# GpSimd's order of stages in a pipelined attention turn, with one added wait

## The edit

Only GpSimd's list of stages is changed, and a wait is added to the gather stage. The same stages and the same instructions run in each turn. The scatters and gathers stand at other places, and gather 3 (with the four behind it in the same list) waits until a semaphore says that the transposed normed rows (`xn_t`) of the sequence two before the gathered one have been written by ScalarE. In this list that is `nxt`, since the gathered one is `next`.

```diff
             ORDER["pool"] = (
-                ("cur", "sel", 8), ("nxt", "hold", 1), ("nxt", "hold", 2), ("nxt", "hold", 3), ("cur", "sel", 10), ("cur", "sel", 11),
-                ("old", "scatter", 4), ("cur", "sel", 12), ("cur", "sel", 13), ("next", "gather", 0), ("next", "gather", 1),
-                ("next", "gather", 2), ("old", "scatter", 5), ("old", "scatter", 6), ("old", "scatter", 7), ("cur", "sel", 15),
-                ("prev", "residual", 0), ("cur", "sel", 16), ("cur", "sel", 17), ("next", "gather", 3), ("prev", "residual", 1),
-                ("cur", "sel", 18), ("prev", "residual", 2), ("prev", "residual", 3), ("nxt", "sel", 0), ("far", "qk3", 0),
-                ("far", "qk3", 1), ("past", "scatter", 0), ("far", "qk3", 2), ("far", "qk3", 3), ("nxt", "sel", 1), ("nxt", "sel", 2),
-                ("nxt", "sel", 3), ("next", "gather", 4), ("cur", "mix", 0), ("cur", "mix", 1), ("next", "gather", 5), ("nxt", "sel", 5),
-                ("nxt", "sel", 6), ("cur", "mix", 2), ("next", "gather", 6), ("next", "gather", 7), ("cur", "mix", 3), ("nxt", "sel", 7),
-                ("past", "scatter", 1), ("far", "hold", 0), ("past", "scatter", 2), ("past", "scatter", 3),
+                ("cur", "sel", 8), ("old", "scatter", 3), ("old", "scatter", 4), ("nxt", "hold", 1), ("old", "scatter", 5),
+                ("old", "scatter", 6), ("nxt", "hold", 2), ("nxt", "hold", 3), ("cur", "sel", 10), ("cur", "sel", 11),
+                ("cur", "sel", 12), ("cur", "sel", 13), ("cur", "sel", 15), ("prev", "residual", 0), ("cur", "sel", 16),
+                ("cur", "sel", 17), ("prev", "residual", 1), ("old", "scatter", 7), ("next", "gather", 0), ("next", "gather", 1),
+                ("cur", "sel", 18), ("next", "gather", 2), ("prev", "residual", 2), ("prev", "residual", 3), ("next", "gather", 3),
+                ("next", "gather", 4), ("nxt", "sel", 0), ("next", "gather", 5), ("far", "qk3", 0), ("next", "gather", 6),
+                ("far", "qk3", 1), ("next", "gather", 7), ("far", "qk3", 2), ("past", "scatter", 0), ("far", "qk3", 3),
+                ("nxt", "sel", 1), ("nxt", "sel", 2), ("nxt", "sel", 3), ("cur", "mix", 0), ("cur", "mix", 1), ("nxt", "sel", 5),
+                ("nxt", "sel", 6), ("cur", "mix", 2), ("past", "scatter", 1), ("past", "scatter", 2), ("cur", "mix", 3),
+                ("nxt", "sel", 7), ("far", "hold", 0),
             )
...
                                 need(pool, la_t_ready, s)
                                 pool.tensor_copy(id_cur[:, :], ids[:, bass.ts(s, QB)]).then_inc(id_ready, 1)
                                 pool.wait_ge(id_ready, s + 1)
+                            if arg == 3:
+                                need(pool, xn_t_done, KT * (s - 1))
                             q = arg // 2
```

## What the kernel has to compute

```python
h = emb_weight[x] + (lora_A[:, x].T @ lora_B.T) * 2.0            # rows gathered by token
n = layernorm(h)
q, k, v = split(n @ Wqkv + bqkv)                                 # 16 heads of width 16
local  = softmax(where(|i - j| <= 64, q @ k.T / 4, -inf)) @ v
globl  = softmax(q @ k[:64].T / 4) @ v[:64]
gate   = sigmoid(n @ Wg + bg)
h = h + ((1 - gate) * local + gate * globl) @ Wout + bout
n = layernorm(h)
# router: top 2 of 8 experts with limited capacity, each token-expert pair gets a slot
h = h + n + sum over the 2 experts of weight * (silu(n @ w1[e]) @ w2[e])
```

## The kernel as it stood

| what | value |
|---|---|
| median of 3 runs | 3941.16 us |
| the profiled execution | 3950.34 us, span 3948.5 us |
| mean granted clock of TensorE | 0.935 of full speed |
| busy, share of the span: TensorE, VectorE, ScalarE, GpSimd | 90%, 58%, 50%, 58% |
| one of GpSimd's attention turns | 1066.29 to 1134.58 us |
| 500 to 1800 us (attention), TensorE busy | 1175.75 of 1300 us |
| the same, line 740's waits for GpSimd's selects | 10.6 us, 24 waits |
| the same, one scatter, LoRA gather, embedding gather on GpSimd, mean | 997, 986, 972 ns |
| 2700 to 3948 us (experts), TensorE busy | 1205.49 of 1248 us |

### One profiled run, no edit

The page is one execution under the profiler, slowest core; times in us unless marked ns, Lnnn a source line. Parts: engine busy times, 40 slices in busy tenths (PEclk is TensorE's granted clock), DMA queues, the critical chain, the costliest instruction groups (busy, mean ns, idle before and its releaser), DMA issues. The chain is left out here.

```text
span 3948.5 us, 119187 instructions
## 1 busy us (share of the span) xinstructions
PE 3538.7 (90%) x47729; PEld 2865.2 (73%) x47730; DVE 2286.5 (58%) x5585; ACT 1990.2 (50%) x3119; POOL 2303.7 (58%) x2659
## 2 busy tenths in 40 slices
PE   2799898989999898889899839999999998999998
PEld 1455565656566566656566539999999998999998
DVE  4577777777778777677877534343434343344333
ACT  0466566656556565556666514343434444344343
POOL 2466767767677667667776634444444444444443
PEclk8799989999989898999999859999999999999999
DMA  5444444444454445444444223232323233322222
GB/s 113 141 152 134 144 130 144 134 142 133 142 134 148 125 140 137 125 140 133 143 139 139 73 75 68 50 67 44 70 49 66 48 68 65 48 49 45 45 44 40
DMA packets 240810, 397.78 MB, mean 101 GB/s; under 512 B 34692, under 2 KB 148820, under 8 KB 240244
## 3 DMA queue, kind: packets, MB, share of 16 engines
q1 hardware_dynamic: 167908, 299.07, 25.4%
q0 software_dynamic: 70512, 91.16, 13.6%
q10 hardware_dynamic: 1952, 1.31, 0.2%
HBM read 198.55 MB, written 192.88 MB: 99 GB/s over the span
## 5 line engine op out<-in xcount | busy, mean ns | idle before, releaser
L1332 POOL DMA_INDIRECT out_y<-out_t,tok_out x264 | 425.2, 1611 | 765.3 <-DMA out_y<-out_t,tok_out 410.9
L1478 ACT ACTIVATE act<-psS 128x512 f32<-128x512 f32 x528 | 316.5, 600 | 906.9 <-PE psS L1406 906.9
L1540 DVE TENSOR_TENSOR h_lo<-act,h_hi 128x512 fp32r<-128x512 f32 x528 | 367.6, 696 | 585.1 <-ACT h_hi L1479 585.1
L864 ACT ACTIVATE pl<-psS 128x896 f32<-128x896 f32 x512 | 468.5, 915 | 299.8 <-PE psS L712 293.5
L1441 PE MATMUL psO<-w_hi,h_hi 128*128 128x256 f32 x2112 | 598.5, 283 | 0.0
L1441 PE MATMUL psO<-w_lo,h_hi 128*128 128x256 f32 x2112 | 588.7, 279 | 0.0
L1441 PE MATMUL psO<-w_hi,h_lo 128*128 128x256 f32 x2112 | 587.6, 278 | 0.0
L541 POOL TENSOR_SCALAR_AFFINE_SELECT pl<-pl 128x512 f32<-128x512 f32 x512 | 334.4, 653 | 403.6 <-ACT pl L864 402.2
L1406 PE MATMUL psS<-xg_hi,w_hi 128*128 128x256 f32 x1984 | 551.7, 278 | 0.0
L1406 PE MATMUL psS<-xg_hi,w_lo 128*128 128x256 f32 x1984 | 551.5, 278 | 0.0
L1406 PE MATMUL psS<-xg_lo,w_hi 128*128 128x256 f32 x1984 | 551.3, 278 | 0.0
(11 more groups left out here) (230 smaller groups left out, 7953.2 us busy)
## 6 DMA issues: line engine op xcount, KB each, us to landing
qk_scr<-qk SPq DMA_DIRECT2D x64, 768.0 KB
Q<-qk_scr SPq DMA_DIRECT2D x128, 384.0 KB, 4.5
K<-qk_scr SPq DMA_DIRECT2D x128, 384.0 KB, 5.3
qk_scr<-qk SPq DMA_DIRECT2D x64, 512.0 KB
qk_scr<-qk SPq DMA_DIRECT2D x64, 256.0 KB
h_rows<-held SPq DMA_DIRECT2D x32, 512.0 KB
hb<-h_rows SPq DMA_DIRECT2D x32, 512.0 KB
out_y<-h SPq DMA_DIRECT2D x32, 512.0 KB
```

The source lines that it names most:

```text
L864: act.activation(pl[:, v, half, :, lo:hi], psS[:, 0:2, lo:hi], ACT.Exp, scale=SCALE).then_inc(exp_done, 1)
L1332: pool.indirect_dma_start(out=y[:, :], in_=out_t[:, tile.out, s, :], in_offset=None, out_offset=bass.IndirectOffsetOnAxis(ap=tok_out[:, ti ...
L1478: act.activation(act32[:, b, :, 0:cols], src, ACT.Silu)
L1540: dve.tensor_tensor(h_lo[:, 2 * b:2 * b + 2, 0:cols], act32[:, b, :, 0:cols], h_hi[:, 2 * b:2 * b + 2, 0:cols].bitcast(F32), ALU.subtract) ...
```

## Forecast, written ahead of the run

The prediction took TensorE to set the pace in the 32 attention turns. From 3941 us it added 31 for delayed selects and took off 17 for moved scatters: about 3955 us, range 3900 to 3995.

## Timing with the edit

The kernel now needs 1.5% more time.

The changed kernel took 4002.69 us (median of 8 runs, 3997.53 to 4013.22) against 3942.68 us of the kernel before (10 runs): a ratio of 1.0149, with a 95% interval of 1.013 to 1.0169. It is slower by about 60 us. The profiled execution took 3989.62 us, span 3987.7 us; that of the kernel before took 3950.34 us, so the two profiles lie 39 us apart and not 60.

What follows compares the result with a forecast made beforehand.

Steps and rivals of the forecast that it cites:

- TensorE sets the pace, and only what makes it wait can move the end: 32 attention turns: TensorE busy 1175.75 of 1300 us; only late probability-times-values matmuls or a late VectorE mix move the end.
- The added wait is idle: Gather stage: the transposed rows waited for belong to a turn whose TensorE stage is over when GpSimd gets there.
- Scatters moved away from select 8 give back up to 17 us: Two scatters ahead of select 8 move into a 2.72 us pause: at most about 0.56 us a turn, 17 over 31.
- Three gathers beside the qk3 subtractions delay selects 1 to 3 by 3.1 us, so the first matmul of probabilities times values waits, and 1.0 us a turn passes on: After GpSimd's long pause: selects end some 3.1 us later, first values matmul starts about 1.3 later; 31 us over 31 turns.
- VectorE has little queued, so no more than 1.0 us passes on: At the transposes feeding VectorE's mix: VectorE busy 2.93 of 3 us with little queued, so 1.0 us a turn counted.
- If the shifted waits keep the clock at 1.00 where it had been 0.50, the time ends at 3900 us: After TensorE's 2.10 us wait: half of six slow microseconds returns in perhaps half the turns; faster by over 0.5%: chance 0.26.

Runs made afterwards that it cites:

- The early part: GpSimd's list from select 8 to the last residual; changed alone, with the rest as in the kernel before, it measured 3959.37 us, ratio 1.0067.
- the late part put back alone: Changed kernel with GpSimd's list from select 0 of the next sequence on as before the change; 3959.37 us, ratio 1.0067 to the kernel before.

## Looking back

### Why the prediction was wrong

The prediction, 3955 us with a range of 3900 to 3995, lay on the slower side, but the change cost 60 us (3942.68 to 4002.69), and it cost them on another path than the one that was summed. That the direction came out is luck in so far.

**The main cause.** In the changed order one small cast of VectorE each turn (m_cut, which cuts the row maxima to bfloat16, 0.11 us of work) arrives while GpSimd's last qk3 subtraction runs, with six selects close behind it. It takes 3.9 us instead of 0.4. The next max stage, whose result TensorE needs, stands behind it in VectorE's list. With nothing moved, but GpSimd made to wait for its own select three times a turn, the cast took 0.91 us and the kernel 3929.45 us, 73 us less by the medians, the same as before the change (ratio 0.9991, 0.9966 to 1.0016). The same waits in the kernel before made it slower (3959.09 us), and such waits at the other long run of GpSimd left the time at 3996.92 us, though they shortened another held-up VectorE instruction from 4.11 to 1.10 us. So it is this one hold-up, and neither the waits as such nor VectorE's lost time in general. Taking the hold-up away does not bring the old course back, though: TensorE's wait for VectorE's qk_rest, which the change had also brought, stays at 31.3 us in 500 to 1800 us, and a clock of 0.936 against 0.923 before the change makes up for it. Moving three gathers took that other wait away and gave back 22 us at most (3980.50 us).

**Point by point.**

- "TensorE sets the pace, and only what makes it wait can move the end": right as far as it goes. TensorE's idle time per turn rose from 6.55 to 7.50 us.
- "The added wait is idle": the trace bears it out. From 500 to 1800 us no gather is listed as waiting for ScalarE's transposed rows, and the gathers' longest listed waits are 0.3 us. The wait was not removed alone, but the kernel with GpSimd's waits for its own selects kept it and lost nothing.
- "Scatters moved away from select 8 give back up to 17 us": the waits meant did go, from 10.6 to 1.5 us in 500 to 1800 us. Of the 10.6 only 3.9 were waits of the matmuls themselves; 6.7 were of their weight loads. What their going was worth at the end was not isolated.
- "Three gathers beside the qk3 subtractions delay selects 1 to 3 by 3.1 us, so the first matmul of probabilities times values waits, and 1.0 us a turn passes on": this is the step that failed. Select 1 did start later, 10.79 us behind select 0 instead of 8.17. But the values matmul did not wait for it: it started at 1040.59 us, and select 1 had ended at 1038.24. TensorE itself had come late. What moved the end was the cast, held up for 3.9 us behind the subtraction and the selects.
- "VectorE has little queued, so no more than 1.0 us passes on": this took VectorE's instructions as fixed in length. They were not: 132 us more for the same 5585 instructions. The rows of before had the warning. A coef product of 32 elements a partition took 1.08 us there, and its mean in 500 to 1800 us was 1009 ns against 0.18 us at best.
- "If the shifted waits keep the clock at 1.00 where it had been 0.50, the time ends at 3900 us": the condition came true at that place and the result did not. TensorE's 2.10 us wait was gone and the matmuls behind it ran at 1.00 (1044.22 to 1050.22 us), but the slow stretch had moved ahead, to 0.60 and 0.50 from 1033 to 1039 us, behind a new wait of 1.53 us for VectorE's qk_rest. On average the clock went from 0.923 to 0.916.

**Why the cost is larger than the hold-up looks.** Over 27 turns the changed kernel's turn is 2.45 us longer than that of the kernel with GpSimd's waits for its own selects (68.95 and 66.50 us): TensorE is idle for 1.09 us more (7.50 and 6.41) and busy for 1.36 us more, at a mean granted clock of 0.916 against 0.936. In the one pair of turns looked at closely, the max matmuls behind the cast start 1.17 us later, and two stretches of 6 us later in the turn ran at 0.96 and 0.76 instead of 1.00. Whether the hold-up brings that lower clock about is not shown; the kernel before has the same two values there without it.

**Why VectorE is held up.** The Trainium skill, "SBUF — State Buffer", section "Who interferes with whom", says that VectorE and GpSimd share a pair of SBUF ports, that casts can enter a mode that uses it, and that whoever issues first has the pair for the whole instruction while the other blocks. The trace agrees that the cast is blocked while GpSimd works. It differs in the length: the cast stayed blocked over six selects (3.88 us), where one would be about 0.6 us.

**What stays open.** Why the cast in the kernel before got in between two selects that followed each other as closely (0.38 us), and in the changed kernel did not, is not settled. In the changed kernel it arrived ahead of the selects, in the kernel before in the middle of them; no run isolated that. Nor is it settled how GpSimd's waits for its own selects let the cast in: it got in after the first select, ahead of the first of these waits. A visible gap is not needed either, since in the changed kernel the cast came in at the change from the last select to the mix sum, which follows without one. The early part's own 22 us were not traced to an instruction; with the late part put back alone (3959.37 us) TensorE's waits for the selects of its values matmuls were 33.1 us in 500 to 1800 us, against 10.6 before the change. That it is the port pair, and not something else that both engines need, is the reading by the Trainium skill; the runs show only that GpSimd's instructions hold VectorE up, and that waits in GpSimd's list change for how long.

### What to carry to other kernels

A row of GpSimd instructions that follow each other closely can hold up a VectorE instruction from SBUF to SBUF for several of them (six here), and how long depends on where in the row it arrives. So before moving work in GpSimd's list look where VectorE's short SBUF instructions fall and what TensorE needs behind them. VectorE's mean durations are no constants: compare the mean of each small group with its shortest instance; a factor of five was the sign here. Where such an instruction stands ahead of the critical engine's input, a wait of GpSimd for its own last result is worth a try: here it gave back 73 us, more than either reordering (43 us with the late part of the list put back, at most 22 us with three gathers moved). Measure it, since in the kernel before, where that cast was hardly held up, the same waits cost 22 us.

### What the runs showed of the hardware that was not expected

- A cast with 0.11 us of work took 3.88 us when it arrived just ahead of six selects of 0.62 to 0.64 us each, and 0.38 us when it arrived in the middle of six such selects in the kernel before. It took 0.91 us when GpSimd waited for its own result after every second select, though it got in ahead of the first of these waits.
- A VectorE product (xn_wg, 0.41 us at its shortest) was held up for 4.11 us behind six GpSimd instructions, and shortening it to 1.10 us changed nothing in the time (3996.92 against 4002.69 us).
- TensorE's slow stretch went with its wait: it ran at 0.50 behind a wait of 2.10 us before the change, and in the changed kernel's turn at 0.60 and 0.50 behind a wait of 1.53 us some 11 us earlier, while the old place ran at 1.00.
